# Attention stacks in a d-major layout with longer runs, later transfers moved to GpSimd, and one convolution term in bf16

## What was changed

- The rows of the q and k weights (and their biases, by a trip through DRAM) are put in another order, d-major within a group of four heads. A group's part is then 64 rows, and one stack slot is 16 partitions of 8 KB in one run. A load fills up to four slots with one or two parts.
- ScalarE writes the high part (bf16) straight from PSUM; VectorE makes the remainder from PSUM and casts the middle part; the low parts are made by VectorE (k of batch 0) and GpSimd (the rest). Stores are per group and part.
- SyncE (q) and ScalarE (k) bring the stacks of groups 0 and 1. GpSimd asks for those of groups 2 and 3 after the first step's rows have arrived in the q stack, and behind them for the constants, convolution weights, grid and coefficients, which ScalarE and SyncE asked for at the start before.
- SyncE's loop over the steps is written out, with its waits for groups 2 and 3 ahead of their first step.
- The tenth matmul of the offsets has bf16 operands with nine rows (the bias in three bf16 parts) instead of f32 with three.

```diff
+        def low_part(engine, b, op):
+            u = 2 * b + op
+            engine.wait_ge(mid_ready, u + 1)
+            engine.tensor_sub(parts[:, u, 2, :], left[b][:, op, :], parts[:, u, 1, :]).then_inc(low_ready[op], 1)
+
+        def store_rows(engine, g, op, part):
...
+            half = g % 2 * (CH // 2)
+            engine.dma_start((q_rows, k_rows)[op][g, part], parts[half:half + CH // 2, u, part, :]
+                             ).then_inc(rows_out[op][g][part], STEP)
+
+        def load_slots(engine, g, op, slots, copies, first, count):
+            rows = (q_rows, k_rows)[op][g, first:first + count].rearrange("s (d h) n -> (s d) (h n)", h=GROUP)
+            dst = (q_stack, k_stack)[op][HD * slots:HD * (slots + copies * count), g * GROUP * PIX:(g + 1) * GROUP * PIX]
+            if copies > 1:
+                rows = rows.unsqueeze(0).to_broadcast([copies, count * HD, GROUP * PIX])
+            engine.dma_start(dst, rows).then_inc(stacks_in[op][g], STEP)
+
+        def stack_up(engine, g, op):
...
+            store_rows(engine, g, op, 0)
+            store_rows(engine, g, op, 1)
+            engine.wait_ge(rows_out[op][g][0], STEP)
+            if op == 0:
+                load(0, 2, 0, 1)
+                load(4, 1, 0, 1)
+                store_rows(engine, g, op, 2)
+                engine.wait_ge(rows_out[op][g][1], STEP)
+                load(2, 2, 1, 1)
+                engine.wait_ge(rows_out[op][g][2], STEP)
+                load(5, 1, 2, 1)
...
@@ SyncE
             stack_up(sp, 0, 0)
+            stack_up(sp, 1, 0)
...
-            step_rows(0, 0)
-            for g in range(1, GROUPS):
-                wait_stacks(sp, g)
-            with sp.Fori(0, GROUPS - 1) as g:
-                step_rows(g, 1)
-                step_rows(g + 1, 0)
-            step_rows(GROUPS - 1, 1)
+            for s in range(2 * GROUPS):
+                if s == 2:
+                    wait_stacks(sp, 2)
+                if s == 3:
+                    wait_stacks(sp, 3)
+                step_rows(s // 2, s % 2)
@@ GpSimd
-            for op in (1, 0):
-                split(nc.gpsimd, 1, op, 1)
+            low_part(nc.gpsimd, 0, 0)
+            low_part(nc.gpsimd, 1, 0)
+            low_part(nc.gpsimd, 1, 1)
...
                 if g == 0:
-                    stack_up(pool, 1, 0)
+                    pool.wait_ge(max_in, STEP)
+                    for late in (2, 3):
+                        for op in range(2):
+                            stack_up(pool, late, op)
+                    pool.dma_start(cst_sb[:, 128:], cst[:, 128:]).then_inc(cst_in, STEP)
...
+                    pool.dma_start(wdc_slots[:, :, 1:TAPS, :], wdc_taps[:, :, 0:TAPS - 1, :]).then_inc(conv_in, STEP)
+                    pool.dma_start(wdc_slots[:, :, 0:1, :], wdc_taps[:, :, TAPS - 1:TAPS, :]).then_inc(conv_in, STEP)
+                    pool.dma_start(woff_sb[:, :, :, :], w_off).then_inc(conv_in, STEP)
...
+                    pool.dma_start(coef_sb[:, :].bitcast(U16), coef).then_inc(coef_in, STEP)
@@ ScalarE
+            high_parts(0)
+            store_rows(act, 0, 1, 0)
+            high_parts(1)
+            store_rows(act, 0, 1, 1)
+            act.wait_ge(rows_out[1][0][0], STEP)
+            load_slots(act, 0, 1, 5, 1, 0, 1)
+            store_rows(act, 0, 1, 2)
+            act.wait_ge(rows_out[1][0][1], STEP)
+            load_slots(act, 0, 1, 0, 2, 0, 2)
+            act.wait_ge(rows_out[1][0][2], STEP)
+            load_slots(act, 0, 1, 4, 1, 2, 1)
+            stack_up(act, 1, 1)
@@ VectorE
+            left_and_mid(0, 0)
+            left_and_mid(0, 1)
+            low_part(nc.vector, 0, 1)
+            left_and_mid(1, 0)
+            left_and_mid(1, 1)
...
+            for op in range(2):
+                dve.wait_ge(low_ready[op], BATCH)
@@ TensorE
-                            pe.wait_ge(whole_ready, n - 3)
+                            pe.wait_ge(left_ready, n - 3)
...
-                        mm = nc.tensor.matmul(tile, cbias_sb[:, layer * 32:(layer + 1) * 32],
-                                              grid_sb[:, half * HALF:(half + 1) * HALF], start=False, stop=True)
+                        mm = nc.tensor.matmul(tile, bias9[:, layer * 32:(layer + 1) * 32],
+                                              grid9[:, half * HALF:(half + 1) * HALF], start=False, stop=True)
```

More of the change, by code:

```diff
@@ L79 @@
 STEP = 16
+STACK_LOADS = (4, 3)
 def w_slot(k):
@@ L179, in sem @@
             return ctx.enter_context(nc.semaphore(name))
-        q_parts = nc.dram_tensor("q_parts", (BATCH, 3, CH, PIX), BF16).ap()
-        k_parts = nc.dram_tensor("k_parts", (BATCH, 3, CH, PIX), BF16).ap()
+        q_rows = nc.dram_tensor("q_rows", (GROUPS, 3, CH // 2, PIX), BF16).ap()
+        k_rows = nc.dram_tensor("k_rows", (GROUPS, 3, CH // 2, PIX), BF16).ap()
+        qk_bias = nc.dram_tensor("qk_bias", (CH, 2), F32).ap()
         max_rows = nc.dram_tensor("max_rows", (2 * GROUPS, 2 * MAXT * 128), BF16).ap()
@@ L188, in program @@
         prm_sb = sb("prm_sb", [128, prm.shape[1]])
+        qkb_sb = sb("qkb_sb", [128, 2])
         wdc_sb = sb("wdc_sb", [128, 2, TAPS * CH])
         woff_sb = sb("woff_sb", [128, 2, TAPS, 32])
-        cbias_sb = sb("cbias_sb", [3, 2 * 32])
-        grid_sb = sb("grid_sb", [3, PIX])
+        cbias_sb = sb("cbias_sb", [9, 2 * 32])
+        bias_left = sb("bias_left", [9, 2 * 32])
+        bias_hi = sb("bias_hi", [9, 2 * 32], BF16)
+        bias_sub = sb("bias_sub", [9, 2 * 32])
+        bias9 = sb("bias9", [9, 2 * 32], BF16)
+        grid9 = sb("grid9", [9, PIX], BF16)
         coef_sb = sb("coef_sb", [128, coef.shape[1]], BF16)
@@ L195, in program @@
         flat = sb("flat", [128, BATCH, PIX])
+        grid_sb = flat[0:9, 0, :]
         acc0 = sb("acc0", [128, PIX])
@@ L230, in program @@
         proj = prm_sb[:, 384:640].rearrange("p (g o) -> p g o", g=2)
-        qk_b = prm_sb[:, 640:642]
+        qk_b = qkb_sb[:, :]
         proj_b = prm_sb[:, 642:643]
@@ L267, in program @@
         v_all = carve(BATCH * KT * HEADS * 32).rearrange("p (b t h e) -> p b t h e", b=BATCH, t=KT, h=HEADS)
-        bv_sb = carve(CH)
-        early = at[0]
+        bv_sb = acc0[:, 0:CH]
         v_grp = carve(KT * GROUP * 32).rearrange("p (t j e) -> p t j e", t=KT, j=GROUP)
+        h_at = at[0]
         probs = carve(PBUF * HALF).rearrange("p (u n) -> p u n", u=PBUF)
+        parts = carve(4 * 3 * PIX // 2).bitcast(BF16).rearrange("p (u s n) -> p u s n", u=4, s=3)
+        left1 = carve(2 * PIX).rearrange("p (u n) -> p u n", u=2)
         o_all = arena[:, arena.shape[1] - 2 * GROUPS * HALF:].rearrange("p (u n) -> p u n", u=2 * GROUPS)
         recip = acc0[:, :].rearrange("p (b n) -> p b n", b=BATCH)
-        at[0] = early
+        at[0] = h_at
         h_sb = carve(BATCH * PIX).rearrange("p (b n) -> p b n", b=BATCH)
-        whole = carve(4 * PIX).rearrange("p (u n) -> p u n", u=4)
-        left = carve(2 * PIX).rearrange("p (u n) -> p u n", u=2)
-        parts = carve(4 * 3 * PIX // 2).bitcast(BF16).rearrange("p (u s n) -> p u s n", u=4, s=3)
+        left0 = carve(2 * PIX).rearrange("p (u n) -> p u n", u=2)
+        left = (left0, left1)
+        w_rows = cur[:, 0, :, :].rearrange("p h w -> p (h w)")[:, 0:2 * CH]
         ps = ctx.enter_context(nc.psum_tensor("ps", [128, 8, HALF], F32))
-        x_in, cst_in, prm_in, bv_in, coef_in, conv_in, ones_in = [sem(n) for n in (
-            "x_in", "cst_in", "prm_in", "bv_in", "coef_in", "conv_in", "ones_in")]
+        x_in, gmat_in, cst_in, prm_in, wv_in, bias_out, bias_in, bv_in, coef_in, conv_in, ones_in = [sem(n) for n in (
+            "x_in", "gmat_in", "cst_in", "prm_in", "wv_in", "bias_out", "bias_in", "bv_in", "coef_in", "conv_in",
+            "ones_in")]
         consts_set, v_ones, border_set = sem("consts_set"), sem("v_ones"), sem("border_set")
@@ L290, in program @@
             "gn_stats", "gn_group", "gn_taken", "gn_var", "gn_sd")]
[L291 to L295, removed]
+        w_ready, h_ready, qk_mm, v_mm, v_ready = [sem(n) for n in ("w_ready", "h_ready", "qk_mm", "v_mm", "v_ready")]
+        high_ready, left_ready, mid_ready = [sem(n) for n in ("high_ready", "left_ready", "mid_ready")]
+        low_ready = [sem(f"low_ready_{o}") for o in "qk"]
+        rows_out = [[[sem(f"rows_out_{o}{g}{s}") for s in range(3)] for g in range(GROUPS)] for o in "qk"]
         stacks_in = [[sem(f"stacks_in_{o}{g}") for g in range(GROUPS)] for o in "qk"]
@@ L308, in program @@
             "acc_done", "acc_copied", "acc_added", "norm_ready", "res_ready", "relu_done", "out_done")]
+        grid_in = sem("grid_in")
         place_chain, place_ready, limit_set, limit_in, coefs_ready = [sem(n) for n in (
@@ new lines, in store_rows @@
+        def store_rows(engine, g, op, part):
+            b = g // 2
+            u = 2 * b + op
+            if part == 0:
+                engine.wait_ge(high_ready, 2 * u + 2)
+            elif part == 1:
+                engine.wait_ge(mid_ready, u + 1)
+            else:
```

(107 more changed lines are left out.)

## The program it belongs to

```python
# x: (2, 128, 32, 32) f32
h = group_norm(x, 32 groups)
q, k, v = split(einsum('oc,bchw->bohw', qkv_w, h) + qkv_b)        # 8 heads of 16, 1024 pixels
out = softmax(q k^T * hd**-0.5) v
x = x + proj(out)
residual = x
for layer in (1, 2):
    # six offset fields from a 3x3 convolution, nine taps sampled bilinearly, then a 3x3 contraction
    dy, dx = build_offset(conv2d(x, w_tm, b_tm), conv2d(x, w_tr, b_tr))
    x = group_norm(deform_conv(x, dy, dx, w_dc))
    x = relu(x) if layer == 1 else relu(x + residual)
```

## Baseline

| quantity | value |
|---|---|
| measured time, median of 3 | 531.91 us (530.6 to 533.15) |
| profiled execution, its own time | 533.47 us |
| its span in the trace | 531.7 us |
| TensorE busy (matmul) | 449.0 us, 84% |
| VectorE / ScalarE / GpSimd busy | 347.3 / 235.5 / 48.9 us |
| DMA traffic | 15.04 MB, of which 13.47 MB in the first 110 us |
| busy share of the DMA engines, 0 to 40 us / 40 to 55 / 55 to 70 / 70 to 80 | 0.72 / 1.02 / 1.07 / 0.68 |
| tenth offset matmul (L1164, f32) | 16 records of 0.60 us (median), none before 288.9 us |
| mean granted TensorE clock | 0.927 of full speed |

### Profiler output for the unedited kernel

The page is one execution under the profiler, slowest core; times in us unless marked ns, Lnnn a source line. Parts: engine busy times, 40 slices in busy tenths (PEclk is TensorE's granted clock), DMA queues, the critical chain, the costliest instruction groups (busy, mean ns, idle before and its releaser), DMA issues.

```text
span 531.7 us, 8838 instructions
## 1 busy us (share of the span) xinstructions
PE 449.0 (84%) x3046; PEld 189.7 (36%) x3046; DVE 347.3 (65%) x480; ACT 235.5 (44%) x455; POOL 48.9 (9%) x82
## 2 busy tenths in 40 slices
PE   0734838999999999999889776998999899988991
PEld 0320102222222222222122223555655565556771
DVE  6654955887788787886133666466857674767743
ACT  1400005666767766776733264128133812281211
POOL 4094400000000000021001022000010001000000
PEclk9985557999999999999999995999999989999996
DMA  8299970000000000000000000000000000000101
GB/s 289 73 182 190 179 96 1 2 1 2 0 1 0 1 0 1 0 1 2 1 1 0 2 0 1 1 2 1 1 1 2 1 1 1 1 2 2 41 1 44
DMA packets 8481, 15.04 MB, mean 28 GB/s; under 512 B 2763, under 2 KB 3083, under 8 KB 8446
## 3 DMA queue, kind: packets, MB, share of 16 engines
q10 hardware_dynamic: 3772, 7.32, 7.0%
q1 hardware_dynamic: 3762, 4.81, 3.8%
q0 software_dynamic: 912, 2.43, 2.5%
HBM read 10.23 MB, written 4.26 MB: 27 GB/s over the span
## 4 chain that ended last, share of the span: by engine, by line
PE 74%; DVE 10%; ACT 6%; DMA 6%; issue 3%; ACTq 0%; SPq 0%; DVEq 0%
PE ps L1253 14%; PE ps L1076 13%; PE ps L1087 11%; PE ps L1176 11%; PE ps L1068 9%; PE ps L1161 4%; DVE mx L724 4%; DMA k_parts<-arena 3%; ACT arena L598 2%; DMA max_rows<-mxT 2%; PE ps L1049 2%; PE ps L1184 2%; ACT arena L572 2%; PE ps L1142 2%; PE ps L1193 1%
## 5 line engine op out<-in xcount | busy, mean ns | idle before, releaser
L724 DVE TENSOR_REDUCE mx<-ps 128x1 f32<-128x1024 f32 x128 | 152.8, 1222 | 49.7 <-PE ps L1068 48.5
L572 ACT ACTIVATE arena<-ps 128x512 f32<-128x512 f32 x256 | 139.1, 595 | 82.8 <-PE ps L1076 80.8
L1068 PE MATMUL ps<-arena 96*128 (+1 forms) x256 | 104.6, 427 | 14.4 <-DMA arena<-k_parts 10.7
L1076 PE MATMUL ps<-arena 98*128 (+1 forms) x256 | 98.5, 392 | 19.7 <-DMA arena<-max_rows 9.0
L1253 PE MATMUL ps<-arena 128*128 128x140 f32 (+9 forms) x576 | 80.6, 295 | 6.7 <-DVE arena L909 6.7
L588 ACT COPY arena<-ps 128x512 f32<-128x512 f32 x32 | 18.7, 585 | 127.6 <-PE ps L1176 127.6
L1253 PEld LDWEIGHTS ps<-arena 128*128 128x128 f32 x576 | 69.9, 196 | 13.8 <-DVE arena L909 8.1
L1076 PEld LDWEIGHTS ps<-arena 98*128 (+1 forms) x256 | 24.1, 97 | 123.2 <-ACT arena L572 59.7
L1087 PE MATMUL ps<-arena 128*32 128x512 f32 x512 | 67.4, 604 | 0.0
L1176 PE MATMUL ps<-wdc_sb,flat 128*32 128x256 f32 x1024 | 64.2, 392 | 0.0
L1176 PEld LDWEIGHTS ps<-wdc_sb,flat 128*32 128x32 f32 x1024 | 30.7, 112 | 27.7 <-issue 11.0
(11 more groups left out here) (121 smaller groups left out, 303.0 us busy)
## 6 DMA issues: line engine op xcount, KB each, us to landing
arena<-k_parts ACTq DMA_DIRECT2D x24, 128.0 KB, 8.9
arena<-q_parts SPq DMA_DIRECT2D x12, 128.0 KB, 4.6
k_parts<-arena ACTq DMA_DIRECT2D x6, 256.0 KB, 7.8
arena<-q_parts POOLq DMA_DIRECT2D x12, 128.0 KB, 9.8
wdc_sb<-in_w_dc ACTq DMA_DIRECT2D x1, 1024.0 KB
q_parts<-arena SPq DMA_DIRECT2D x3, 256.0 KB, 2.1
q_parts<-arena POOLq DMA_DIRECT2D x3, 256.0 KB, 4.5
coef_sb<-in_coef ACTq DMA_DIRECT2D x1, 578.2 KB, 7.3
```

The lines of the kernel that those rows point to most:

```text
L572: nc.scalar.activation(probs[:, u % PBUF, :], ps[:, u % 2, :], ACT.Exp, scale=float(HD) ** -0.5).then_inc(probs_ready, 1)
L724: nc.vector.reduce_max(mx[:, i:i + 1], ps[:, buf:buf + 2, :], AX.XY).then_inc(max_taken, 1)
L1068: last = nc.tensor.matmul(ps[:, 2 + 2 * (i % 2) + keys, :], q_stack[0:STACK, head_cols(g, j, qt * 128, 128)], k_stack[0:STACK, head_cols(g ...
L1076: nc.tensor.matmul(ps[:, u % 2, :], k_stack[0:STACK + 2, head_cols(g, j, kt * 128, 128)], q_stack[0:STACK + 2, head_cols(g, j, half * HALF ...
```

## On the chip

Change in run time: +3.7%.

The changed kernel takes 552.13 us (median of 4 runs, 547.78 to 553.59) against 531.46 us before; the ratio is 1.0371 with a 95% interval of 1.0307 to 1.0435. It is slower by 21 us, where 17 us less were forecast.

What follows compares the result with a forecast made beforehand. Up to the first exponential the kernel was taken as one chain of waits, with DMA engines busy on work not needed yet. 532 - 19 (earlier scores) - 2 (bf16 term) + 4 (stalls) = 515 us, range 507 to 523.

Steps and rivals of the forecast that it cites:

- scores 19 us earlier: Start of the scores: near 62 us instead of after 80.9, by earlier maxima and a shorter first row trip; -19 us.
- the bf16 term: Offsets' coordinates in bf16: drops most of sixteen 0.6 us records, which run beside other column tiles; about -2 us.
- stalls from GpSimd's traffic: Second and third row trips meet GpSimd's 4.6 MB of stores and stack traffic and 2 MB of weights; +4 us.
- Last load near 34 us, the maxima 10 us earlier.: Key stack before the first scores: last load near 34 us, VectorE free at about 36, maxima some 10 us earlier.
- An idle DMA carries the first rows in a short time, 8 to 9 us less.: First rows' trip: on an idle DMA it lands in 1.4 us instead of 10.9, giving about 8 to 9 us.
- The way to the other side: GpSimd's queue brings batch 1's stacks too late for SyncE; TensorE idles over 20 us, 537 us; chance of slower 0.03.

## Afterwards

### Why the prediction was wrong

The prediction was 515 us, from: scores 19 us earlier, the bf16 term -2 us, stalls from GpSimd's traffic +4 us. Measured were 552.1 us against 531.5 before.

**The main cause.** The change fills two copies of a stack slot with one transfer, whose source is 2 copies x 16 or 32 rows of 8 KB. Such a transfer is worked off by two DMA engines of the sixteen. The trace shows it in two ways: while TensorE waited for the first group's last key loads, two packets were in flight for 97% of the time (49.5 to 56.5 us), and in the record of semaphores, which has an entry for every addition that a transfer makes, a plain load from SyncE's or ScalarE's queue leaves 16 entries and a load of two copies 3, of which one comes as it is issued. Written as one transfer per copy, with the same bytes and the same 8 KB runs, the kernel took 512.8 us instead of 552.1: this form alone costs 39.4 us, and what is left of the change gains 18 us over the kernel before (ratio 0.9672, interval 0.961 to 0.9734). That the leading count of 2 is the reason, not the repetition, is shown by a kernel whose key loads read two separate blocks of 16 rows with nothing repeated: 532.1 us, with 3 entries for each such load, and the last key loads of the first group kept TensorE waiting until 50.8 us instead of 36.8. The Trainium skill's page "DMA: Bandwidth & Descriptors", section "Why a DMA increments its semaphore by 16 and not by 1", states this rule: the number of engines is the largest one up to 16 that divides the slowest dimension above 1 of both source and destination. With that rule the traces agree: 3 entries against 16, and the DMA share was 0.14 and 0.19 (2.2 and 3.0 engines) while TensorE waited, and 0.91 to 1.06 with the copies split.

**"Last load near 34 us, the maxima 10 us earlier."** This step failed. It priced the loads by their bytes, as if the pipe freed of the weights were open to them, and never looked at the shape of their source. The last key loads were in at 56.6 us, 23.4 us after they had been asked for, and the maxima started at 57.9 us, 10.9 us later than before. With the copies split the loads were in at 36.8, still 2.8 us later than forecast but without effect, and the maxima started at 37.6, where the products and splits (free at 36) had put them. The repeated loads of groups 0 and 1 cost 19.2 us: with these alone split, the kernel took 532.9 us instead of 552.1.

**"An idle DMA carries the first rows in a short time, 8 to 9 us less."** Right. The row trip, on which a step's maxima go through DRAM into the q stack, took, from the issue of its first store to that of its load, 3.1 us (77.4 to 80.5) against 12.3 us before (66.5 to 78.8), a gain of 9.2 us. It is why the scores began only 2 us later than before although the maxima were 11 us late.

**"+4 us of stalls when the second and third trips meet GpSimd's traffic."** The collision was named, its size and its reason were not. With the loads of groups 2 and 3 left repeated and the others split, the kernel took 532.9 us, 20.1 us more than with all of them split, and the stores of the second and third trip took 13.4 and 16.4 us to the next issue. Split everywhere, with as much traffic from GpSimd, they took 4.8 and 2.7 us and the collision cost nothing that can be seen. It is not the amount of traffic: in the changed kernel's second trip the engines are 0 to 0.2 busy from 106 to 113 us, as its DMA view of 102 to 113 us shows:

```profile
DMA  1219395983030300020202001111110102020101
```

In its third trip the weights are under way too, and the engines are 0.89 busy from 137 to 145 us. But they are not the cause: asked for a group later, with the loads still repeated, the kernel stayed at 552.2 us, and the third trip's stores took 10.7 us, of which 8 before any weights were asked for. The record of semaphores shows what held the trips. Each of a trip's four small stores leaves 16 entries. In both stalled trips 14 of each 16 were there early, by 104.9 and 137.6 us; the last two of each came up to 8 and 13 us later, one store after another, until 113.1 and 150.7 us. So a small store is spread over the engines and waits for its share on the two that are crowded. GpSimd's own chain was hit in the same way: it waited up to 15.9 us for a store of 128 KB, of which 14 of the 16 entries were there by 106 us and the last two came at 118 and 119.

The stalls also cost clock. After each of them the score matmuls stand in the chain with 0.43 us each, where with the clock up they have 0.22 to 0.39; the granted clock was 0.80 and 0.82 in 105 to 130 and 130 to 155 us, and 1.00 in the same windows with the copies split. A part of the time is spent at 1.2 GHz instead of 2.4.

**"The bf16 term gives about 2 us."** Its record fell from 0.60 us (two for each product) to 0.38 us (one), and VectorE's waits for it from 20.6 to 15.3 us in all. Everything behind the last row trip became 3.7 us shorter. The size is about right; this term was not tried alone, so the 3.7 us may hold something else of the change.

**The way to the other side**, the stacks of batch 1 coming later than SyncE needs them, at 537 us, had the right direction and the wrong mechanism. They did not come late: group 2's stacks were in at 118.5 us and group 3's at 155.5, and SyncE, which waits for them ahead of its third and fourth trip, issued these at 134.8 and 171.7 us. What stalled were the row trips beside GpSimd's loads, and the first half of the loss came from the hardware queues of SyncE and ScalarE.

The rest of the sum stands: -19 us for the earlier scores was -18.7 us in the kernel with split copies (60.1 against 78.8 us at the first trip's last load), and that kernel's 512.8 us lies 2 us under the forecast. In part that is luck: the stalls were 0.6 us there instead of 4, and the end gained 3.3 us instead of 2.

### What to carry to other kernels

Before pricing a transfer by its bytes, read the leading count of its source and its destination. Two copies or two blocks ahead of the rows put a transfer on two engines here; one transfer for each, with 16 or more rows ahead, costs one more issue (about 0.5 us of a queue) and gave 39 us here. A low DMA share during a wait for a DMA is the sign of it; and a short transfer that suddenly takes ten times its usual 1.4 us may be behind such a load of another queue, so look at what is in flight before blaming the amount of traffic.

### What the runs showed of the hardware that was not expected

- GpSimd's software queue splits by the same count as the hardware queues. Its repeated key load of 512 KB, asked for at 99.1 us, was in between 117.6 and 118.5 us together with a plain one behind it, and from 105.5 to 113 us two packets were in flight for 89% of the time, though it leaves 16 entries of its semaphore. A packet of 8 KB took 0.31 us (median) on this queue between 87 and 95 us, and 0.60 us between 105 and 113.
- Repeated loads from the two hardware queues do not spread over different engines. From 38 to 56.5 us, with q's and k's loads and stores in flight, two packets were in flight for 88% of the time, not four, and of the 16 entries of the next group's first stores 14 were there by 37.1 us; the last two came at 44.6 and 45.3 us for q and at 57.5 and 58.4 us for k. Two repeated q loads of GpSimd's, asked for at 85.6 and 87.2 us, did spread: from 89.3 to 93.5 us four packets were in flight for 94% of the time.
- The stores of a row trip, four of 2 KB and 1.4 us each when undisturbed, took about 11 us while the engines were mostly 0 to 0.2 busy. With the copies split, at a share of 0.57 to 0.70, the trip took 4.8 us to the next issue, as it did before the change with almost nothing in flight. What matters to a small transfer is that none of its engines is crowded, not how busy they are on average.
